# Attention maxima and exponentials of two heads in one instruction over two neighbouring PSUM banks

## The diff under test

The eight PSUM banks are allocated as four pairs. One maxima instruction and one exponential now take both heads of a pair, with 768 elements per partition. Each waits for the second head's matmul and raises its counter by 2 at its end. The matmuls and their waits stay as they are.

```diff
@@ -104,7 +104,9 @@
             return ctx.enter_context(nc.sbuf_tensor(name, shape, dt))
 
 
-        bank = [ctx.enter_context(nc.psum_tensor(f"bank{i}", [P, 512], F32)) for i in range(8)]
+
+        twins = [ctx.enter_context(nc.psum_tensor(f"bank{2 * i}", [P, 2, 512], F32)) for i in range(4)]
+        bank = [twins[i // 2][:, i % 2, :] for i in range(8)]
         const = sb("const", [P, C_END])
         ident = const[:, C_ID:C_ID + P]
         x = sb("x", [P, NT, D])
@@ -673,10 +675,10 @@
                                        scale=col(KSGN)).then_inc(part, 1)
 
                     def exponents(n, g, pair):
-                        for r in pair:
-                            act.wait_ge(st_full, n * R + (TURN[r] + 1))
-                            act.activation(prob[:, g % 2, r, :], bank[A_BANK + r][:, 0:3 * P],
-                                           ACT.Exp).then_inc(p_ready, 1)
+                        r = pair[0]
+                        act.wait_ge(st_full, n * R + (TURN[r + 1] + 1))
+                        act.activation(prob[:, g % 2, r:r + 2, :], twins[(A_BANK + r) // 2][:, :, 0:3 * P],
+                                       ACT.Exp).then_inc(p_ready, 2)
 
                     def store_outputs(b, half):
                         act.wait_ge(p_used, b * G + half * 2 + 2)
@@ -754,9 +756,12 @@
                                                  op1=ALU.add).then_inc(qk_ready, 1)
 
                     def maxima(n, g, r):
-                        dve.wait_ge(s_full, n * R + r + 1)
-                        dve.tensor_reduce(mx[:, :, g * R + r], bank[A_BANK + r][:, 0:3 * P].rearrange(
-                            "p (k j) -> p k j", k=3), AX.X, ALU.max).then_inc(max_done, 1)
+
+
+                        dve.wait_ge(s_full, n * R + r + 2)
+                        dve.tensor_reduce(mx[:, :, g * R + r:g * R + r + 2].rearrange("p k h -> p h k"),
+                                          twins[(A_BANK + r) // 2][:, :, 0:3 * P].rearrange("p h (k j) -> p h k j", k=3),
+                                          AX.X, ALU.max).then_inc(max_done, 2)
 
                     def tops(n, g):
 
@@ -802,8 +807,7 @@
                             if not final or g == 0:
                                 join(n + 3, par if g == 0 else 1 - par, (g + 3) % G)
                             if ahead:
-                                for r in PAIRS[0]:
-                                    maxima(n + 2, (g + 2) % G, r)
+                                maxima(n + 2, (g + 2) % G, PAIRS[0][0])
                             if more:
                                 with_max(n + 1, par if g < G - 1 else 1 - par, (g + 1) % G)
                             if g == 0:
@@ -815,8 +819,7 @@
                                 else:
                                     store_y(b - 1)
                             if ahead:
-                                for r in PAIRS[1]:
-                                    maxima(n + 2, (g + 2) % G, r)
+                                maxima(n + 2, (g + 2) % G, PAIRS[1][0])
 
                     dve.memset(va[:, :, :, :, DH:DH + 1], 1.0).then_inc(zero, 1)
                     dve.memset(rden[:, :, :], 0.0).then_inc(x_done, 1)
@@ -824,12 +827,12 @@
                     dve.memset(bank[U_BANK][:, :], 0.0).then_inc(zero, 1)
                     join(0, 0, 0)
                     join(1, 0, 1)
-                    for r in range(R):
-                        maxima(0, 0, r)
+                    for pair in PAIRS:
+                        maxima(0, 0, pair[0])
                     tops(0, 0)
                     join(2, 0, 2)
-                    for r in range(R):
-                        maxima(1, 1, r)
+                    for pair in PAIRS:
+                        maxima(1, 1, pair[0])
                     dve.wait_ge(zero, 3)
                     with_max(0, 0, 0)
                     sequences(dve, phase)
```

## The computation

```python
xh = x.reshape(b, t, h, c)                      # 16 heads of 8, x already layer-normed
q = jnp.einsum('bthc,oc->btho', xh, Wq) * scale
k = jnp.einsum('bthc,oc->btho', xh, Wk) * scale
v = jnp.einsum('bthc,oc->btho', xh, Wv)
scores = jnp.einsum('bihc,bjhc->bhij', q, k)
scores = jnp.where(j > i, -jnp.inf, scores)
attn = jax.nn.softmax(scores, axis=-1)
y = jnp.einsum('bhij,bjhc->bihc', attn, v).reshape(b, t, d)
return y @ Wu.T + bu
```

## Where the time went without the edit

| | |
|---|---|
| time, median of 3 runs | 1300.86 us (1297.18 to 1304.44) |
| the profiled execution: time, span | 1305.13 us, 1303.3 us |
| first and last start of an exponential (L678) | 51.9 us, 326.5 us |
| busy over the span: TensorE, VectorE, ScalarE | 1110.9, 1066.1, 810.8 us |
| from 36 to 300 us: TensorE, VectorE, ScalarE busy, of 264 us | 250.26, 222.85, 173.35 us |
| granted TensorE clock from 36 to 300 us, share of full | 0.96 |
| exponential of one head, 128x384 (L678), 256 times, mean | 488 ns |
| ScalarE copy of 128x256 (L664); of 128x512 (L685), from PSUM | 0.40 us; 605 ns |
| maxima of one head, 128x384 (L758), 256 times, mean | 551 ns |
| a VectorE operation on 128x512 elsewhere (L1199), mean | 689 ns |
| ScalarE idle ahead of L678, waiting for TensorE | 91.1 us in 112 waits |

### One profiled run, no edit

One profiled execution on the slowest core, in us unless ns is written; L12 is line 12 of the kernel. 1 busy time (PEld: TensorE's weight loads), 2 busy tenths in 40 slices (PEclk: granted clock), 3 DMA queues, 4 the chain that ended last, 5 costly groups with the idle time before them and its releaser, 6 DMA issues. The chain is left out here.

```text
span 1303.3 us, 20220 instructions
## 1 busy us (share of the span) xinstructions
PE 1110.9 (85%) x6811; PEld 833.6 (64%) x6811; DVE 1066.1 (82%) x3021; ACT 810.8 (62%) x1525; POOL 125.2 (10%) x293
## 2 busy tenths in 40 slices
PE   2799999999787899999999977959899988556685
PEld 2456565655665677888888864538777777444564
DVE  6588888887467589788887774969999999969997
ACT  3466666666477698999999976735444444226341
POOL 1122222221022000000000000000000000002331
PEclk9699999999579899999999987979999999877897
DMA  3331111100000033111121100000000000000001
GB/s 114 115 130 50 43 41 42 50 26 2 1 1 1 4 97 101 48 49 49 46 64 47 49 17 1 1 1 1 1 1 1 1 1 2 0 18 0 9 25 32
DMA packets 36055, 41.69 MB, mean 32 GB/s; under 512 B 3008, under 2 KB 25264, under 8 KB 35952
## 3 DMA queue, kind: packets, MB, share of 16 engines
q1 hardware_dynamic: 35952, 40.41, 10.1%
HBM read 33.40 MB, written 7.00 MB: 31 GB/s over the span
## 5 line engine op out<-in xcount | busy, mean ns | idle before, releaser
L1199 DVE TENSOR_TENSOR ffn_hl<-ffn_hid,ffn_hh 128x512 fp32r<-128x512 f32 x256 | 173.0, 689 | 85.9 <-ACT ffn_hh L1140 83.8
L1132 ACT ACTIVATE ffn_hid<-bank,ffn_b1T 128x512 f32<-128x512 f32 x256 | 175.9, 687 | 33.9 <-PE bank L1038 26.7
L1722 ACT ACTIVATE delta_kwq<-bank 128x512 f32<-128x512 f32 x192 | 107.1, 605 | 121.7 <-DVE delta_corr L1752 82.1
L678 ACT ACTIVATE att_prob<-bank 128x384 f32<-128x384 f32 x256 | 111.6, 488 | 91.1 <-PE bank L507 91.1
L1140 ACT ACTIVATE ffn_hh<-ffn_hid 128x512 fp32r<-128x512 f32 x256 | 161.9, 632 | 8.2
L758 DVE TENSOR_REDUCE att_mx<-bank 128x3 f32<-128x384 f32 x256 | 130.0, 551 | 9.6 <-PE bank L493 7.9
L1669 PE MATMUL bank<-delta_kq,delta_sel 128*128 128x256 f32 x512 | 116.2, 381 | 0.0
L2031 POOL TENSOR_TENSOR fp_hid<-fp_silu,fp_up 128x352 f32<-128x352 f32 x32 | 35.0, 1113 | 811.9 <-ACT fp_up L1960 760.9
L1036 PE MATMUL bank<-ffn_xh,ffn_w1h 128*128 128x512 f32 x256 | 106.6, 416 | 0.0
L1669 PEld LDWEIGHTS bank<-delta_kq,delta_sel 128*128 128x128 f32 x512 | 96.2, 190 | 12.5
L1054 PE MATMUL bank<-ffn_hh,ffn_w2h 128*128 128x512 f32 x256 | 101.1, 395 | 2.7 <-DVE ffnw_w1n L1233 2.5
(11 more groups left out here) (244 smaller groups left out, 2435.2 us busy)
## 6 DMA issues: line engine op xcount, KB each, us to landing
ffnw_w1n<-gates SPq DMA_DIRECT2D x64, 256.0 KB, 3.2
att_stack<-att_halves SPq DMA_DIRECT2D x64, 128.0 KB, 2.7
att_halves<-att_xs SPq DMA_DIRECT2D x16, 256.0 KB, 2.2
x<-in_L_attn_x SPq DMA_DIRECT2D x4, 512.0 KB, 6.4
ffnw_w2n<-in_L_ffn_w SPq DMA_DIRECT2D x1, 2048.0 KB
out_x<-x SPq DMA_DIRECT2D x8, 256.0 KB, 2.2
fp4w<-ffnw_w2n SPq DMA_DIRECT2D x1, 560.0 KB, 3.1
const<-in_const SPq DMA_DIRECT2D x1, 400.0 KB
```

The source lines that it names most:

```text
L678: act.activation(prob[:, g % 2, r, :], bank[A_BANK + r][:, 0:3 * P], ACT.Exp).then_inc(p_ready, 1)
L1132: act.activation(hid[:, n % 4, :], bank[n % 4][:, :], ACT.Gelu_apprx_tanh, bias=b1T[:, n:n + 1]).then_inc(hid_ready, 1)
L1199: dve.tensor_tensor(hl[:, n % 4, :], hid[:, n % 4, :], hh[:, n % 4, :].bitcast(F32), ALU.subtract).then_inc(hl_ready, 1)
L1722: act.activation(to[:, e:e + 2], bank[RING[m % EARLY]][:, :].rearrange("p (e m b) -> p e m b", e=2, b=B), ACT.Identity).then_inc(spread_in, 1)
```

## On the chip

New time over old: 1.0049, so close to no change.

The changed kernel took 1307.17 us (median of 15 runs, 1305.58 to 1310.62) against 1300.11 us for the kernel before (15 runs, 1294.70 to 1305.45): the ratio is 1.0049, with a 95% interval of 1.0034 to 1.0064. It is slower by about 7 us (7.1 by the medians, 6.4 by the ratio); the profiled execution has a span of 1306.1 us.

A forecast was written before the change was run, and what follows sets the result against it. A loop through three engines, about 4.3 us, 64 times, was taken to bound the attention; 0.11 added less 0.13 saved gives -0.02 to -0.05 us a step, 1 to 3 us less: 1298.5 us, between 1292 and 1304.5.

The forecast's parts named there:

- shorter maxima: VectorE in the attention loop: one maxima instruction of 768 elements takes 0.965 us against 1.01, 0.05 us saved a step.
- both masks after the maxima: TensorE before the second burst: two masks behind the maxima take 0.39 us where one takes 0.28, 0.11 us added.
- shorter exponential, until split has begun its join: ScalarE in the attention loop: one exponential of 768 elements takes 0.79 us against 0.87 for the pair, 0.08 us saved.
- waiting for the second head's matmul: Ahead of the paired exponential on ScalarE: the wait for the second matmul costs almost nothing.
- The way to the other side: Two-bank exponential costs as much as the pair, delayed mask paid in full: 0.1 us a step, 1307 us; slower 0.11.
- the first burst: TensorE's earlier burst of a step: it has the same new delay, but its followers have about half a microsecond to spare.

The follow-up runs named there:

- maxima in pairs alone: Kernel after with the exponentials put back to one instruction for each head, maxima still in pairs; 1303.69 us, ratio 1.0020 against the kernel before.
- exponentials in pairs alone: Kernel after with the maxima put back to one instruction for each head, exponentials still in pairs; 1304.13 us, ratio 1.0034 against the kernel before.

## Review

### Why the prediction was wrong

The prediction was 1298.5 us, a small gain; the kernel took 1307.17 us, 7 us more than before. The change makes work shorter on two engines. But a step of the attention is set by a loop: a burst of TensorE's score matmuls, the exponential of heads 0 and 1, split (ScalarE's two copies that begin a later group's q and k), join (VectorE's two instructions that finish them), the maxima, the mask matmuls, the next burst. Around it the change makes a pair start with its later head, be signalled with its later head, and take its wait out of the instruction. Per step, of 4.333 us:

| us per step | forecast | measured | shown by |
|---|---|---|---|
| shorter maxima | -0.05 | -0.06 | maxima in pairs alone |
| both masks after the maxima | +0.11 | +0.10 | kernel before with only the signal of the maxima late: 0.462 for 0.357 us from maxima to burst, 4.445 us a step |
| shorter exponential, until split has begun its join | -0.08 | -0.06 | the two traces, and exponentials in pairs alone |
| waiting for the second head's matmul | almost 0 | +0.035 | kernel before with only that wait late: 4.370 us |
| wait outside the exponential | none | +0.06 | kernel before with only the exponentials' signal raised by 2: 4.395 us; kernel after with both counters raised by 1: 4.356 us, for 4.419 |
| sum | -0.02 to -0.05 | +0.08, and 0.086 from the two steps | |

- **What bounds the kernel.** The forecast said that no engine limits the attention, but a loop: burst of matmuls, exponential, split, join, maxima, mask, burst. That held: each edit moved the distance that it should, and the step became longer or shorter by the same amount to within 0.01 us. (That the distances add up to the step shows nothing by itself, as each is measured from where the last one ends.)
- **The masks.** The forecast said that a common signal puts both mask matmuls behind the maxima and costs 0.11 us. That held, and it is the largest single cost: with each maxima instruction left as it was and only the signal of the first head given with the second's, the kernel took 1309.09 us against 1300.86 us, as much as the whole change. That delay was measured as 0.10 us a step.
- **The maxima.** 0.965 us was estimated, 0.953 us measured; the 0.05 us saved were 0.06.
- **The exponential, which is the step that failed.** The forecast said 0.08 us saved and a wait for the second matmul that "costs almost nothing"; it had no term for how the exponential waits. Its duration was nearly right (0.79 estimated, 0.812 measured), and so was the time given back to split and join: 0.047 and 0.010 us. But it starts 0.096 us later behind the burst, and gives back all of that gain and more. Two parts make it up. The second head's matmul is signalled 0.035 us after the first's, which the trace of before does not show, because ScalarE only waited for the first and TensorE's ends are modelled (the two had one row of 0.28 us). And 0.06 us is the wait as a separate instruction, since the exponential raises its counter by 2. The view of one source line shows the instruction (128 separate waits after, against 62 in the kernel before, on exponentials that wait for two counters), and so does the compiled program; what it costs no trace of before showed, since there it never stood ahead of the exponentials of heads 0 and 1.
- **Once, at the start.** The separate wait also stands ahead of the load of the exponential's table, which moved from 50.62 to 52.04 us and no longer runs while TensorE is at the first scores: 1.4 us, which the forecast did not have.
- **The sum.** 64 x 0.086 + 1.4 = 6.9 us, of 7.1 us measured (4.4 to 8.3 by the interval). With the counters counting pairs by 1, so that these separate waits are gone and all else of the change stays, the kernel took 1301.85 us beside 1302.31 us for the kernel before. By the traces that took 0.063 us off each step and 1.5 us off the first exponential (51.87 for 53.34 us), and the last one starts at 327.0 and not at 333.6 us. What is then left of the step is +0.023 us (4.356), 1.5 us in 64 steps, which the times of the kernel cannot tell from nothing (0.9982 to 1.0023).
- **The way to the other side.** The forecast gave 1307 us for it, from two conditions: an exponential over two banks as dear as the pair, and the delayed mask paid in full. The time came out so, but only the second held. The exponential over two banks took 0.812 against 0.87 us, and its later start and the late table load made up the difference; that the number agrees is luck. Of the first burst, the forecast said that its same delay finds half a microsecond to spare; no run changed that burst alone, but the terms that the runs show add up to 0.08 of the 0.086 us, which leaves at most 0.01 us for it.

The kernel became slower for two main reasons, of about the same size: the common signal of the maxima (0.10 us a step) takes back more than the shorter maxima save on VectorE (0.06), and the later start of the exponential (0.096 us a step and 1.4 us once) takes back more than ScalarE saves (0.06). With the exponentials' counter raised by 1 and not 2, the change is about even.

The Trainium skill, Perfetto Trace Analysis, section Optimizing Scalar/DVE Operations, says that grouping "can improve throughput if the engine is saturated", and that where the two engines are not saturated but cause bubbles elsewhere, breaking instructions up may let work finish sooner. The traces agree with the second: from 36 to 300 us of the kernel before, ScalarE was busy 173.35 and VectorE 222.85 of 264 us, and separate signals of the two maxima were worth 0.10 us a step. Neither engine was saturated in this attention, so no run shows the first. The Trainium skill, TensorE: Matmul & The Clock Gate, section The cost: per-tile semaphore tail, says that the increments of neighbouring tile matmuls serialize, with about 26 ns for each in its model. The 0.035 us between the two heads' signals, which come from matmuls in different rows of the array, is of that size; no run here varies their number, so that this is the cause is argued and not shown.

### What to carry to other kernels

Merging two instructions makes them shorter (here 0.06 us of a step on each engine), but on a loop of dependences add what starts later for want of the second input and what follows later for want of the first signal, and set that against the saving. When a merged instruction must raise a counter, let the counter count merged pieces by 1 and rescale those who wait: an increment of 2 put the wait into an instruction of its own, 0.06 us each time on ScalarE, which stood idle there, and drew a table load behind the wait. Look in the compiled program, or in the view of the wait's source line, for waits that have left their instruction; the ordered view of a trace does not name them.

### What the runs showed of the hardware

- In the programs of these runs no exponential or maxima that raised its semaphore by 2 also held its wait: the wait became a separate instruction, and the exponential behind it started 0.06 us later (0.595 for 0.533 us; 0.629 for 0.569 us with 768 elements). On VectorE, which came to the maxima straight from join, the same separate wait cost nothing that shows (0.868 and 0.461 us around it with an increment of 2, 0.864 and 0.468 with 1). Whether the sequencer or the queue behind it takes these 0.06 us was not measured.
- A separate wait in front of a table load held the load too: the 1.28 us load, which had run while TensorE made the first scores, came 1.4 us later.
- One exponential over 768 elements in two banks took 0.812 us, two of 384 took 0.87 us together, and halves over two banks (0.87 us for the two) took no longer than whole heads in one bank.
- Of two matmuls whose records start and end together (0.28 us for both), an exponential that waits for the second started 0.035 us later than one that waits for the first.
